# Sharing the product of SSM state and q between VectorE and GpSimd in a two-layer decoder

## The chip, the cores and the metric

One core of a Trainium2 chip runs the whole program. The metric is the time on the device in microseconds, from a single launch; lower is better. TensorE (PE) does matrix products, VectorE (DVE), ScalarE (ACT) and GpSimd (POOL) the elementwise work, SyncE (SP) starts transfers. Products of matrices land in PSUM; GpSimd works on SBUF alone in this kernel.

## What is computed

A decoder of two layers over x of 16 batches x 64 tokens x 128. Layer 0: causal attention (16 heads, rotary), cross attention on a context, a mixture of 8 experts with the top 2 of each token. Layer 1: a selective state space model in the place of self attention, a wide masked cross attention (8 heads), and a block of attention and a top-1 mixture of experts. A layer norm follows each part. The change is in the state space model, which in the form of this kernel reads:

```python
# per batch, over 64 tokens t; 256 inner channels, 16 states n
x, z   = split(h @ in_proj.T);  x = silu(causal_conv4(x))
low, k, q = split(x @ x_proj.T)                # 64, 16, 16 columns
u      = 1 / (1 + exp(-max(dt, -80)) + sum_n k[n]**2)     # dt from low
decay  = 1 - u * k[n]**2                       # per channel, state, token
drive  = (x * u) * k[n]
state[n, t] = decay[n, t] * state[n, t-1] + drive[n, t]
y[t]   = sum_n state[n, t] * q[n, t] + D * x[t]
out    = (y * silu(z)) @ out_proj.T
```

## The kernel before

The 1,024 tokens are split into two streams of 512 (8 batches), A (stream 0) and B (stream 1 in the code), which are independent: each has its own SBUF tiles and four PSUM banks, `W[s][:, 0..3, :]`. Every engine has one program, which is a generator of steps for each stream; the order in which an engine takes steps of A and of B is written out as a string of 0 and 1 per engine (`PE_TURNS`, `ACT_TURNS`, `DVE_TURNS`, `POOL_TURNS`, `SP_TURNS`, lines 27 to 43), and `in_turns` (L275) plays it. An engine takes its steps strictly in this order, so a step that waits holds back whatever stands behind it, of both streams. Semaphores of each stream link the engines.

Stages of a stream in order: first attention, cross attention, router and first mixture of experts (`MOE0`: for each expert `gate`, `up` and `gain` matmuls, SiLU on ScalarE, products on VectorE at L843 and L850, `down0`), the state space model, the wide cross attention, the last attention, the last mixture of experts, whose rows are sorted through DRAM.

Ahead of the states stand, for each stream, convolution and z matmuls (L1212 to L1221), the projection to low, k and q (L1224), dt (L1229), the sum of squares (L1234), on VectorE the copy of k and q (L858), a floor (L865), the denominator (L871), its reciprocal (L876) and the product x * u (L879). Channels lie on the 128 partitions in two halves c, tokens on the free axis, so a state is a tile of 128 x 2 x 512. Then for each of 16 states n:

- TensorE spreads the row k[n]**2 over the partitions into bank 1 (`kk_psum`), later k[n] into the same bank (`k_psum`), and q[n] into bank 0 (`q_psum`), with a matmul of 512 columns in bf16 (`spread`).
- VectorE multiplies u with bank 1 into `decays(s, n)` (L886, 128x1008), ScalarE makes 1 minus that (L582).
- ScalarE copies k[n] from bank 1 to SBUF (`key_copies`, L590), GpSimd makes the drive in `states(s, n)` (L439, 128x1024).
- VectorE scans (L900, 128x1024) in place and multiplies the state with q[n] read from bank 0 (L905, 128x1024, both halves c).
- TensorE adds the product to banks 2 and 3 with an identity matrix (L1262, the trace gives it as L1013, the helper `mm`), which frees the state's buffer (`y_psum`). There are two buffers of states, decays and key copies.

The decay of state n + 2 stands behind the product of state n in VectorE's order. The spread of q[n] waits for the product of state n - 1 (`state_used`). After state 15 come the skip term (L912), the product with z (L917), the output projection, its residual and a norm.

Of the kernel before, what the change touches and what calls it, by code (L numbers as in the profile page):

```python
# [26 lines left out]
PE_TURNS = ("000111010001010110100010101111000001111010001011101000101110100010111010001011011100001010100000"  # L27
    "000000000000000000000000011000010110000000001011111110100000100111111101111101001101010001010001"
    "101100010000101110001010001010001000010000100001000010110000011000111100101111111100111111111111"
    "111011111111111101111111110101110111010110111111000010100010110100000101111001011111110101001000"  # L30
    "0000010010001000000000000001011110110111111111111111111111111111")
ACT_TURNS = ("010001011100001101110001101000111100001111000011110000111011001001000011000000001100001101010000"
    "001010110000110000110000100100001010001001001101010011111001111111111111111111110101011001101100"
    "00110001011100100101100111111110000100001001000000000000011111101011111111011111111111")
DVE_TURNS = ("000010111100001110010011000011100111001100001111110000001110011100000011111001110000001111100111"
    "000000111110011100110000111111000000000000000000000010111110001111111111000111111000000000000111"
    "000001000011100011100111001010010000101100000011010000001010011110000000000000001101011110010111"
    "111011111101111110110111111101010101011111100100110011100000011100011111100000011110000110011111"
    "100001110000100111100000010000000110001111111111011011001111110111111101110000011111000011111111"
    "11")  # L40
POOL_TURNS = ("010100000011111001100000000000000000000111000001111111101101111111111001111000011111100001111000"
    "111")
SP_TURNS = ("0011101001001001111")


def columns(*pairs):
    at, n = {}, 0
    for name, width in pairs:
# [24 lines left out]
        "dt_floored", "denominator", "xgain_ready", "decay_raw", "state_used", "y_ready", "dve_step",  # L73
# [25 lines left out]
def post_norm_decoder(nc, a, out):  # L99

    with ExitStack() as ctx:
# [59 lines left out]
        OWNERS = two("OWNERS", [1, 16], I32)  # L161
        SPLITS = two("SPLITS", [96, 4, TOK], BF16)
# [109 lines left out]
        def states(s, n):  # L272
            return KMF[s][:, 4 + 2 * (n % 2):6 + 2 * (n % 2), :]
# [82 lines left out]
        def _(pool):  # L356
            def steps(s):
# [108 lines left out]
        def _(act):  # L466
# [8 lines left out]
            def steps(s):  # L475
# [165 lines left out]
        def _(dve):  # L641
            def steps(s):
# [253 lines left out]
                for n in range(DSTATE):  # L896
                    dve.wait_ge(sem["decay_ready"][s], n + 1)
                    dve.wait_ge(sem["drive_ready"][s], n + 1)
                    state = states(s, n).rearrange("p c t -> p (c t)")
                    step(nc.vector.tensor_tensor_scan(state, decays(s, n).rearrange("p c t -> p (c t)"), state, 0.0,  # L900
                                                      ALU.mult, ALU.add))
# [109 lines left out]
        def _(pe):  # L1011
# [3 lines left out]
            def steps(s):  # L1015
# [224 lines left out]

                pe.wait_ge(sem["parts_placed"][s], 1)
                spread(0, 1, SPK[s], "kk_psum")
                yield True
                for n in range(DSTATE):
# [11 lines left out]
                    else:  # L1256
                        pe.wait_ge(sem["state_used"][s], n)
                    spread(16 + n, 0, SPL[s], "q_psum")
                    yield True
                    if n >= 1:  # L1260
                        for c in range(2):
                            i = mm(W[s][:, 2 + c, :], ident, states(s, n - 1)[:, c, :], start=(n == 1), stop=False)  # L1262
                        i.then_inc(sem["y_psum"][s], 1)
                        yield True
                pe.wait_ge(sem["state_used"][s], DSTATE)
                for c in range(2):
                    i = mm(W[s][:, 2 + c, :], ident, states(s, DSTATE - 1)[:, c, :], start=False)
                i.then_inc(sem["y_psum"][s], 1)
                yield True
# [241 lines left out]
```

## Time and profile before

| | |
|---|---|
| Time, median of 3 runs | 636.7 us (635.28 to 637.53) |
| Profiled execution: time, span | 636.31 us, 634.5 us |
| TensorE busy | 498.7 us (79%) |
| VectorE busy | 395.5 us (62%) |
| ScalarE busy | 241.2 us (38%) |
| GpSimd busy | 155.2 us (24%) |
| Mean granted TensorE clock | 0.825 |

The span runs from the first to the last instruction. Busy time counts neither waits between engines nor the start of transfers; a TensorE instruction's end is modelled. The shares are means over stages with different limits: attention and experts are mostly TensorE's, the stage of the states is another matter, and the end consists of a chain of short steps and transfers.

### The profile page before, as it was taken

To read this page: it belongs to the slowest core of one execution; us is meant where nothing else is said; L and a number is where in the kernel's file an instruction comes from. 1 tells how busy PE (TensorE), PEld (TensorE's weight loads), DVE (VectorE), ACT (ScalarE), POOL (GpSimd) and SP (SyncE) were. 2 spreads that over 40 slices of the span, in tenths; PEclk is the share of its full clock that TensorE was granted. 3 is DMA by queue.
4 is the path that set the end of the run, shared out by engine and by line. 5 is a ranking of instruction groups with operands and counts; after the bars stand their busy time and mean duration, and the time that the engine had idled before them with its cause. 6 is when DMAs were issued, how large, how long until landed. Compare 5 with 4: busy or idle time off the path is not lost.

```text
span 634.5 us, 8681 instructions
## 1 busy us (share of the span) xinstructions
PE 498.7 (79%) x3526; PEld 306.6 (48%) x3526; DVE 395.5 (62%) x618; ACT 241.2 (38%) x362; POOL 155.2 (24%) x122
## 2 busy tenths in 40 slices
PE   6687879898799999789698457667858676698970
PEld 3456467777555455344343112223424555576750
DVE  2963574644552435799878998998957735342231
ACT  3444453333432135333334323332434553453331
POOL 1020300000100003254647465443330022012203
PEclk9987775655799999899897688987789966598985
DMA  8940000000000000000510000100010000102111
GB/s 301 420 166 2 2 1 2 1 2 1 1 1 0 1 0 1 0 1 2 196 70 0 0 0 1 35 1 0 1 36 2 2 1 18 46 18 79 47 34 45
DMA packets 12630, 24.33 MB, mean 38 GB/s; under 512 B 1168, under 2 KB 8464, under 8 KB 12048
## 3 DMA queue, kind: packets, MB, share of 16 engines
q1 hardware_dynamic: 12080, 22.74, 10.0%
q0 software_dynamic: 512, 1.05, 0.5%
q8 instruction: 28, 0.46, 0.3%
q14 instruction: 10, 0.08, 0.0%
HBM read 21.30 MB, written 3.93 MB: 40 GB/s over the span
## 4 chain that ended last, share of the span: by engine, by line
PE 55%; DVE 26%; issue 6%; ACT 6%; DMA 3%; POOL 3%; SPq 0%; DVEq 0%; ACTq 0%; POOLq 0%
PE banks L1013 46%; PE banks L1028 6%; DVE KM L900 6%; DVE KM L905 4%; DVE MX L676 3%; DVE BIG L679 3%; ACT BIG L484 3%; DVE KM L886 2%; ACT X L502 1%; DVE BIG L876 1%; PE banks L1019 1%; PE banks L1371 1%; DVE ST L655 1%; POOL OH L457 1%; DMA OH<-late_y_rows,PLACES 1%
## 5 line engine op out<-in xcount | busy, mean ns | idle before, releaser
L439 POOL TENSOR_TENSOR KM<-V,BIG 128x1024 f32<-128x1024 f32 x32 | 87.3, 2732 | 100.6 <-ACT V L590 100.6
L1013 PE MATMUL banks<-KM,second 128*128 128x512 f32 x128 | 76.6, 729 | 4.4 <-DVE KM L905 4.4
L1013 PE MATMUL banks<-moe,BIG 128*128 128x128 f32 (+1 forms) x476 | 76.6, 310 | 3.3 <-DVE BIG L999 2.6
L391 POOL TENSOR_TENSOR RS<-VE,minus_half 128x4 f32<-128x4 f32 x16 | 16.3, 1020 | 254.1 <-DVE VE L665 254.1
L900 DVE TENSOR_TENSOR_SCAN KM<-KM 128x1024 f32<-128x1024 f32 x32 | 75.1, 2352 | 3.9 <-POOL KM L439 3.9
L1013 PE MATMUL banks<-SPLITS,select_b 96*128 96x512 bf16 (+1 forms) x112 | 44.9, 422 | 41.5 <-DVE KM L905 23.1
L1013 PE MATMUL banks<-V,BIG 128*64 128x18 f32 (+2 forms) x1152 | 54.7, 240 | 19.1 <-ACT BIG L484 19.0
L1013 PEld LDWEIGHTS banks<-V,BIG 128*64 128x64 f32 x1152 | 51.1, 183 | 33.1 <-ACT BIG L484 30.4
L484 ACT COPY BIG<-banks 128x1024 f32<-128x1024 f32 x36 | 36.3, 1012 | 76.1 <-PE banks L1028 76.1
L1028 PE MATMUL banks<-second,BIG 128*128 128x128 f32 x288 | 55.0, 354 | 13.0 <-ACT BIG L480 13.0
L1013 PEld LDWEIGHTS banks<-moe,BIG 128*128 128x128 f32 x476 | 59.0, 195 | 12.8 <-issue 11.3
L676 DVE TENSOR_REDUCE MX<-banks 128x16 f32<-128x1024 f32 (+1 forms) x36 | 43.9, 1218 | 33.5 <-PE banks L1013 33.5
L1013 PEld LDWEIGHTS banks<-SPLITS,select_b 96*128 96x128 bf16 (+1 forms) x112 | 11.0, 102 | 92.3 <-DVE KM L905 32.6
L590 ACT COPY V<-banks 128x512 f32<-128x512 f32 x32 | 18.6, 585 | 96.7 <-PE banks L1013 96.7
L1028 PEld LDWEIGHTS banks<-second,BIG 128*128 128x128 f32 x288 | 43.9, 182 | 17.1 <-ACT BIG L480 15.7
L480 ACT ACTIVATE BIG<-BIG 128x1024 f32<-128x1024 f32 x36 | 38.0, 1058 | 26.9 <-DVE BIG L679 26.8
L679 DVE TENSOR_TENSOR BIG<-banks,MX 128x1024 f32<-128x1024 f32 x36 | 44.0, 1222 | 1.0
L1013 PEld LDWEIGHTS banks<-KM,second 128*128 128x128 f32 x128 | 28.7, 228 | 31.3 <-issue 23.5
L886 DVE TENSOR_TENSOR KM<-banks,BIG 128x1008 f32<-128x1008 f32 x32 | 38.3, 1200 | 8.7 <-PE banks L1013 8.7
L850 DVE TENSOR_TENSOR BIG<-banks,BIG 128x512 f32<-128x512 f32 x32 | 22.0, 687 | 31.1 <-PE banks L1013 24.6
L905 DVE TENSOR_TENSOR KM<-KM,banks 128x1024 f32<-128x1024 f32 x32 | 38.9, 1217 | 0.8
L544 ACT ACTIVATE BIG<-banks 128x512 f32<-128x512 f32 x32 | 19.0, 597 | 52.1 <-PE banks L1013 52.1
(174 smaller groups left out, 687.5 us busy)
## 6 DMA issues: line engine op xcount, KB each, us to landing
moe<-in_w_dram SPq DMA_DIRECT2D x8, 512.0 KB, 11.4
KM<-in_ctx_keys_dram SPq DMA_DIRECT2D x2, 1024.0 KB, 16.3
moe<-in_w2b_dram SPq DMA_DIRECT2D x4, 512.0 KB, 7.8
late_x_rows<-in_zeros_dram SPq DMA_DIRECT2D x2, 704.0 KB, 19.3
V<-in_ones_at_dram SPq DMA_DIRECT2D x2, 576.0 KB, 7.3
V<-in_ctx_values_dram SPq DMA_DIRECT2D x2, 576.0 KB, 17.0
mid<-in_mid_dram SPq DMA_DIRECT2D x1, 1128.0 KB, 9.4
V<-in_wide_values_dram SPq DMA_DIRECT2D x2, 544.0 KB, 3.6
```

What stands on the lines that cost most here:

```text
L439: nc.gpsimd.tensor_tensor(states(s, n), key_copies(s, n).unsqueeze(1).broadcast_to([P, 2, TOK]), XU[s], ALU.mult).then_inc(sem["drive_read ...
L480: nc.scalar.activation(probs(s, c), probs(s, c), ACT.Exp, scale=scale).then_inc(sem["probs_ready"][s], 1)
L484: nc.scalar.copy(probs_t(s, c), W[s][:, 2 * c:2 * c + 2, :].rearrange("p a b -> p (a b)")).then_inc(sem["probsT_ready"][s], 1)
L544: nc.scalar.activation(moe_act(s, e, c), W[s][:, AT0[what] % 3, :], ACT.Silu).then_inc(sem["act_ready"][s], 1)
L676: step(nc.vector.tensor_reduce(mx, sc, AX.X, ALU.max))
L679: nc.vector.tensor_tensor(probs(s, c).rearrange("p (a h k) -> p a h k", a=2, k=keys), sc, mx.unsqueeze(3).broadcast_to([P, 2, heads, keys] ...
L850: nc.vector.tensor_tensor(moe_hidden(s, e, c), W[s][:, AT0[what] % 3, :], moe_act(s, e, c), ALU.mult).then_inc(sem["hidden_ready"][s], 1)
L886: nc.vector.tensor_tensor(decays(s, n).rearrange("p c (b t) -> p c b t", t=64)[:, :, :, 1:64], W[s][:, 1:2, :].rearrange("p c (b t) -> p c ...
L900: step(nc.vector.tensor_tensor_scan(state, decays(s, n).rearrange("p c t -> p (c t)"), state, 0.0, ALU.mult, ALU.add))
L905: nc.vector.tensor_tensor(states(s, n), states(s, n), W[s][:, 0:1, :].broadcast_to([P, 2, TOK]), ALU.mult).then_inc(sem["state_used"][s], 1)
L1013: return nc.tensor.matmul(out_, lhsT, rhs, start=start, stop=stop, skip_group_check=True)
L1028: i = nc.tensor.transpose(flat[:, j * P:j * P + P], probs(s, c)[:, j * P:j * P + P], ident)
```

## The change

VectorE's product with q covers only half c = 0; GpSimd does half c = 1, in a new step behind the drive of the next state. Both read q from SBUF: ScalarE copies bank 0 to `q_rows(s, n)`, which takes turns between two tiles that are free in this stage, `XT` and `R`. The spread of q waits for that copy and not for the product. States have three buffers (a new tile `THIRD`), so a drive waits for the add of three states before. TensorE's add of a half waits for the engine that made it. All five strings of turns are new. The hunks below are, in order: the buffers, GpSimd, ScalarE, VectorE, TensorE.

```diff
         def states(s, n):
-            return KMF[s][:, 4 + 2 * (n % 2):6 + 2 * (n % 2), :]
+            return THIRD[s][:, :, :] if n % 3 == 2 else KMF[s][:, 4 + 2 * (n % 3):6 + 2 * (n % 3), :]
+
+        def q_rows(s, n):
+            return R[s][:, :, :].rearrange("p a b -> p (a b)") if n % 2 else XT[s][:, :]
...
-                for n in range(DSTATE):
-                    pool.wait_ge(sem["kb_ready"][s], n + 1)
-                    if n == 0:
-                        pool.wait_ge(sem["xgain_ready"][s], 1)
-                    if n >= 2:
-                        pool.wait_ge(sem["y_psum"][s], n - 1)
-                    nc.gpsimd.tensor_tensor(states(s, n), key_copies(s, n).unsqueeze(1).broadcast_to([P, 2, TOK]),
-                                            XU[s], ALU.mult).then_inc(sem["drive_ready"][s], 1)
-                    yield True
+                for n in range(DSTATE + 1):
+                    if n < DSTATE:
+                        pool.wait_ge(sem["kb_ready"][s], n + 1)
+                        if n == 0:
+                            pool.wait_ge(sem["xgain_ready"][s], 1)
+                        if n >= 3:
+                            pool.wait_ge(sem["y_psum"][s], n - 2)
+                        nc.gpsimd.tensor_tensor(states(s, n), key_copies(s, n).unsqueeze(1).broadcast_to([P, 2, TOK]),
+                                                XU[s], ALU.mult).then_inc(sem["drive_ready"][s], 1)
+                        yield True
+                    if n >= 1:
+                        pool.wait_ge(sem["scanned"][s], n)
+                        pool.wait_ge(sem["q_copied"][s], n)
+                        nc.gpsimd.tensor_tensor(states(s, n - 1)[:, 1, :], states(s, n - 1)[:, 1, :],
+                                                q_rows(s, n - 1), ALU.mult).then_inc(sem["second_used"][s], 1)
+                        yield True
...
+                def q_copy(n):
+                    act.wait_ge(sem["q_psum"][s], n + 1)
+                    if n >= 2:
+                        act.wait_ge(sem["first_used"][s], n - 1)
+                        act.wait_ge(sem["second_used"][s], n - 1)
+                    nc.scalar.copy(q_rows(s, n), W[s][:, 0, :]).then_inc(sem["q_copied"][s], 1)
+                    yield True
+
                 for n in range(DSTATE):
                     yield from key_copy(n)
                     yield from one_minus(n)
+                    yield from q_copy(n)
...
-                    previous()
-                    dve.wait_ge(sem["q_psum"][s], n + 1)
-                    nc.vector.tensor_tensor(states(s, n), states(s, n), W[s][:, 0:1, :].broadcast_to([P, 2, TOK]),
-                                            ALU.mult).then_inc(sem["state_used"][s], 1)
+                    dve.wait_ge(sem["scanned"][s], n + 1)
+                    dve.wait_ge(sem["q_copied"][s], n + 1)
+                    nc.vector.tensor_tensor(states(s, n)[:, 0, :], states(s, n)[:, 0, :], q_rows(s, n), ALU.mult
+                                            ).then_inc(sem["first_used"][s], 1)
...
+                def add_state(n):
+                    for c in range(2):
+                        pe.wait_ge(sem[("first_used", "second_used")[c]][s], n + 1)
+                        i = mm(W[s][:, 2 + c, :], ident, states(s, n)[:, c, :], start=(n == 0), stop=(n == DSTATE - 1))
+                    i.then_inc(sem["y_psum"][s], 1)
+                    yield True
...
-                        pe.wait_ge(sem["state_used"][s], n)
+                        pe.wait_ge(sem["q_copied"][s], n)
                     spread(16 + n, 0, SPL[s], "q_psum")
```

The turns, decoded, in the stage of the states (VectorE): before, A's states alternate with B's products of the experts 4 to 7 and then B's states with A's wide attention; after, B's experts come ahead of A's first scan, and from A's scan 3 and B's scan 0 on each state of A is followed by one of B. GpSimd, ScalarE and TensorE alternate in the same way. In the attention and expert stages ahead of it B stands a little further behind A than before.

## Rows read from the trace of the kernel before

**Rows 1.** The page, busy tenths of VectorE in 40 slices of the span

```profile
DVE  2963574644552435799878998998957735342231
```

**Rows 2.** Busy time by stretch: us of each engine (instructions), TensorE's clock, DMA

```profile
268.00:406.00 138.00, 105.29 (x279) 43.37 (x277) 127.49 (x96) 49.64 (x68) 74.37 (x35) 0.85 0.09 31
406.00:467.00 61.00, 41.63 (x233) 19.71 (x234) 54.73 (x59) 20.88 (x30) 26.28 (x13) 0.86 0.02 9
...
150.00:171.00 21.00, 15.69 (x120) 12.11 (x119) 9.21 (x49) 10.57 (x20) 2.42 (x4) 0.74 0.00 1
```

**Rows 3.** Groups by line, 267 to 467 us: count, busy us, mean ns, idle before

```profile
L900 DVE TENSOR_TENSOR_SCAN KM<-KM 128x1024 f32<-128x1024 f32 x32 | 75.1, 2352 | 3.9 <-POOL KM L439 3.9
...
L905 DVE TENSOR_TENSOR KM<-KM,banks 128x1024 f32<-128x1024 f32 x32 | 38.9, 1217 | 0.8
...
L886 DVE TENSOR_TENSOR KM<-banks,BIG 128x1008 f32<-128x1008 f32 x31 | 37.1, 1200 | 8.7 <-PE banks L1013 8.7
...
L590 ACT COPY V<-banks 128x512 f32<-128x512 f32 x31 | 18.0, 585 | 95.3 <-PE banks L1013 95.3
```

**Rows 4.** Timeline of VectorE: start us, duration us, instruction

```profile
267.82 2.28 DVE L900 TENSOR_TENSOR_SCAN KM<-KM 128x1024 f32<-128x1024 f32 x1
...
340.37 1.54 DVE L861 TENSOR_TENSOR QT<-OH 32x512 f32<-32x512 f32 x1
...
370.76 4.32 DVE L900 TENSOR_TENSOR_SCAN KM<-KM 128x1024 f32<-128x1024 f32 x1
```

**Rows 5.** Timeline of GpSimd, same columns (x2: two in a row)

```profile
268.45 3.81 POOL L439 TENSOR_TENSOR KM<-V,BIG 128x1024 f32<-128x1024 f32 x1 [0.85 <-ACT V L590]
...
339.02 2.35 POOL L439 TENSOR_TENSOR KM<-V,BIG 128x1024 f32<-128x1024 f32 x1 [3.06 <-ACT V L590]
...
366.68 6.25 POOL L439 TENSOR_TENSOR KM<-V,BIG 128x1024 f32<-128x1024 f32 x2 [2.55 <-ACT V L590]
...
372.88 4.35 POOL L439 TENSOR_TENSOR KM<-V,BIG 128x1024 f32<-128x1024 f32 x1
```

**Rows 6.** Single lines: shortest, median and longest in ns, first and last start

```profile
L905 DVE TENSOR_TENSOR KM<-KM,banks x32: 1205/1220/1222, 270.1 to 465.6; 128x1024 f32<-128x1024 f32 x32
...
L364 POOL TENSOR_TENSOR XB<-X,rows x2: 1272/1277/1282, 11.6 to 13.7; 128x512 f32<-128x512 f32 x2
...
L924 DVE TENSOR_TENSOR R<-OH,X x2: 691/692/693, 457.4 to 502.0; 128x512 f32<-128x512 f32 x2
```

**Rows 7.** Timeline of VectorE, experts and preparation of A's states

```profile
194.28 0.69 DVE L850 TENSOR_TENSOR BIG<-banks,BIG 128x512 f32<-128x512 f32 x1 [3.67 <-PE banks L1013]
...
200.02 0.69 DVE L850 TENSOR_TENSOR BIG<-banks,BIG 128x512 f32<-128x512 f32 x1 [3.67 <-PE banks L1013]
...
224.25 0.69 DVE L712 TENSOR_TENSOR R<-banks,X 128x512 f32<-128x512 f32 x1 [1.27 <-PE banks L1013]
...
251.72 6.55 DVE L876 RECIPROCAL BIG<-BIG 128x1024 f32<-128x1024 f32 x1
```

**Rows 8.** Timeline of TensorE: A's convolution, its z, two adds of a state

```profile
231.97 7.20 PE L1013 MATMUL banks<-PADX,winj 128*128 128x512 f32 x16
...
239.00 1.88 PE L1013 MATMUL banks<-PADX,mid 128*128 128x512 f32 x4
...
370.01 1.88 PE L1013 MATMUL banks<-KM,second 128*128 128x512 f32 x4
...
376.79 3.62 PE L1013 MATMUL banks<-KM,second 128*128 128x512 f32 x4
```

**Rows 9.** Timeline of VectorE: skip term of A and B, q copy of A and B

```profile
405.88 1.40 DVE L912 SCALAR_TENSOR_TENSOR BIG<-BIG,first,banks 128x512 f32<-128x512 f32 x2
...
470.37 1.41 DVE L912 SCALAR_TENSOR_TENSOR BIG<-BIG,first,banks 128x512 f32<-128x512 f32 x2 [1.57 <-PE banks L1013]
...
479.83 0.69 DVE L931 COPY QT<-banks 128x512 f32<-128x512 f32 x1 [1.43 <-PE banks L1013]
...
519.94 0.69 DVE L931 COPY QT<-banks 128x512 f32<-128x512 f32 x1 [0.42 <-PE banks L1013]
```

More of the change, by code:

```diff
@@ L25 @@
 DTR = 64
[L27 to L39, printed above, removed]
+PE_TURNS = ("000111010001010110001000111111000001110100100101001010100010101101001010101101011010010100000000"
+    "001011010000001010011111101010110100100000010110101101001101010101111111011011111110110110100000"
+    "111101100010100000010000111111000011110000111100001111000011110000111100001111000011110000111100"
+    "110011000011001100111100011110011011111001100100110100011010000000001010111001011111110100100000"
+    "0100000100100100000000000000010111111111111111111111111111111111")
@@ new lines @@
+ACT_TURNS = ("010001011100000111110001101000101001010001011100010110101011100001001010111001110011000011010111"
+    "110101000001100110110100010000101000111111000111000111000111000111000111000111000111000111001011"
+    "000110100111000111111010110000110010101100001000011010011111111000001000001001000000000000111011"
+    "1111111011111111111111")
+DVE_TURNS = ("000010111100001110010011000011001001100001111111110000001100100100001100110011000101110000110001"
+    "101111000011001100111100001100000000000000000011010001110001111111111111001111011111010011111100"
+    "000011101001101111011000011111111100000001101000110001010010111001011001011001011001011001011001"
+    "011001011011101011000110001010011010011100100001111100011000111100000000011110011000011110011000"
+    "000111000000001111100000010000000110001111111111000111100111111011111111110000011100100111111111"
@@ L40 @@
     "11")
-POOL_TURNS = ("010100000011111001100000000000000000000111000001111111101101111111111001111000011111100001111000"
-    "111")
-SP_TURNS = ("0011101001001001111")
+POOL_TURNS = ("010100000011111001100011100000000010011101110101011001100110011001100110011001100110011001100110"
+    "01011100111110000111100001111000111")
+SP_TURNS = ("0011101001000101111")
 def columns(*pairs):
@@ L72 @@
         "logits_read", "top_diff", "gates_split", "gain_ready", "hidden_ready", "kq_ready",
-        "dt_floored", "denominator", "xgain_ready", "decay_raw", "state_used", "y_ready", "dve_step",
+        "dt_floored", "denominator", "xgain_ready", "decay_raw", "scanned", "first_used", "second_used", "q_copied", "y_ready", "dve_step",
         "probs_ready", "probsT_ready", "headsT_ready", "normed", "xT_ready", "top_exp", "gT_ready", "act_ready",
@@ L161, in post_norm_decoder @@
         OWNERS = two("OWNERS", [1, 16], I32)
+        THIRD = two("THIRD", [P, 2, TOK])
         SPLITS = two("SPLITS", [96, 4, TOK], BF16)
@@ L899, in steps @@
                     state = states(s, n).rearrange("p c t -> p (c t)")
-                    step(nc.vector.tensor_tensor_scan(state, decays(s, n).rearrange("p c t -> p (c t)"), state, 0.0,
-                                                      ALU.mult, ALU.add))
+                    nc.vector.tensor_tensor_scan(state, decays(s, n).rearrange("p c t -> p (c t)"), state, 0.0,
+                                                 ALU.mult, ALU.add).then_inc(sem["scanned"][s], 1)
                     yield True
-                    previous()
-                    dve.wait_ge(sem["q_psum"][s], n + 1)
-                    nc.vector.tensor_tensor(states(s, n), states(s, n), W[s][:, 0:1, :].broadcast_to([P, 2, TOK]),
-                                            ALU.mult).then_inc(sem["state_used"][s], 1)
+                    dve.wait_ge(sem["scanned"][s], n + 1)
+                    dve.wait_ge(sem["q_copied"][s], n + 1)
+                    nc.vector.tensor_tensor(states(s, n)[:, 0, :], states(s, n)[:, 0, :], q_rows(s, n), ALU.mult
+                                            ).then_inc(sem["first_used"][s], 1)
                     yield True
@@ L1260, in steps @@
                     if n >= 1:
[L1261 to L1269, printed above, removed]
+                        yield from add_state(n - 1)
+                yield from add_state(DSTATE - 1)
                 pe.wait_ge(sem["y_ready"][s], 1)
```

## Prediction, made before the change was run

> **What bounds the kernel now.** I read the page first, then busy time by stretch, then the groups by line, then the timelines of single engines. The page has VectorE at 7 to 9 tenths from the 17th slice to the 29th [rows 1]: that is the stage of the SSM states. By stretch, VectorE works 127.5 of 138 us between 268 and 406 and 54.7 of 61 us until 467, TensorE 105.3 and 41.6, GpSimd 74.4 and 26.3 [rows 2]. So VectorE is the bound there, and it works on four kinds of instruction per state and stream: the decay (1.20 us), the scan (2.35 on average), the product with q (1.22), and whatever the other stream needs [rows 3]. In the turns before, stream 0 (A below) runs its 16 states beside stream 1's (B's) first mixture of experts, then B its 16 beside A's next attention. A's first scan starts at 267.8 [rows 4], its skip term at 405.9, B's at 470.4 [rows 9].
>
> **How two engines share the states.** The second thing to see is that GpSimd and VectorE do not run freely side by side. GpSimd's drive product needs 2.35 us when no scan runs. The one issued at 268.45, in the scan of 267.82 to 270.10, needs 3.81 and ends at 272.26, 2.16 us after the scan's end [rows 4, 5]. The other way: GpSimd's second product of the pair from 366.68 ends at 372.93; the scan issued at 370.76 lasts 4.32 instead of 2.28 and ends at 375.08, 2.15 later; the next GpSimd product, issued at 372.88, ends at 377.23, 2.15 after that scan [rows 4, 5]. So one has the other wait out its whole instruction, in turns, and the waiting one then needs some 0.15 to 0.2 us less than alone. It is not only the scan: VectorE's 32x512 product of two SBUF tiles at 340.37 lasts 1.54 us, until 341.91, 0.54 after GpSimd's product of 339.02 ended [rows 4, 5]. VectorE's products with one operand in PSUM never stretch: all 32 of L905 lie between 1.205 and 1.222 us [rows 6]. For this pair of engines I call the operations that exclude each other "exclusive".
>
> **The change, step by step.**
>
> 1. VectorE's product with q goes from 128x1024 (1.22) to 128x512 of two SBUF tiles, 0.69 by the sum of heads and X [rows 6]: 32 x 0.53 = 17 us less work. But its second operand leaves PSUM, so it becomes exclusive. The trace has no such product of this size against GpSimd. Bounds: 0.69 alone, 0.54 behind a GpSimd instruction (the 32x512 row; the partitions should not matter), and up to the whole 2.35 of a drive in waiting.
>
> 2. GpSimd gets the other half: 32 products of 128x512, 1.28 each [rows 6], 41 us more, exclusive too; by the saving above 1.1 behind VectorE.
>
> 3. ScalarE copies q: 32 x 0.585 (the key copy, same shape, [rows 3]) = 19 us on an engine that works 50 of 138 us there [rows 2]. Hidden; it is made one state ahead, since q's bank no longer waits for the product but for the copy. With that the wait of q's matmul for VectorE's product goes; TensorE is not the bound there, so I count nothing. If ScalarE's cover went, 0.6 us per state would lie on the path.
>
> 4. The third state buffer lets the drive run one state further ahead. GpSimd before is ready and VectorE hardly waits for it, so it frees little by itself. Worth 0; it serves the new overlap.
>
> 5. The turns. Decoding both strings over the steps: before, A's states ran beside B's experts; after, B's experts are finished before A's convolution ends its matmuls, and from A's fourth scan on the streams alternate state by state. The repeating order is VectorE: scan A, q half B, decay B, q half A, decay A, scan B; GpSimd: drive A, q half A, drive B, q half B; TensorE: add A, key A, squared key A, q A, and the same for B. The semaphore behind a GpSimd q half is waited for by TensorE's add, and behind that are queued the key matmuls of both streams, the key copies and so the drives: each engine's queue now goes through both streams within one state. SP's string only moves one of A's steps (its stores) ahead of a B row store near the end, and the wait for the expert weights of the last stage comes earlier, not later: nothing.
>
> **The length of a pair of states.** Without exclusion VectorE would need 2 x (2.28 + 0.69 + 1.20) = 8.3 us per pair. With it: two scans 4.3 to 4.6, two VectorE halves 1.1 to 1.4, two drives 4.3 to 4.7, two GpSimd halves 2.2 to 2.6, one after another: 11.9 to 13.3. The decays (no exclusion) fit beside GpSimd. Walked through in the order above from a scan B at 0: it ends at 2.3; scan A is already at the head and takes 2.2 more, to 4.5; GpSimd's half of B, waiting for scan B's semaphore, comes then, to 5.55; VectorE's half of B to 6.1; drive A to 8.3 (decay B beside it); half of A on VectorE to 8.8, on GpSimd to 9.9; the decay A ends at 9.95, the drive B is just issued before it and holds the next scan until 12.2. So 12.1 per pair, 6.05 per state. For that the drive must be ready in time: after the half comes the add (four matmuls, 1.88 us at the high clock, 3.62 at the low one [rows 8]), a key matmul of 0.4 and a copy of 0.6: 3.1 or 4.8 us. Drive B has 3.8 us (6.1 to 9.9). At the low clock that is 1 us late and the scan goes first. Range of a pair: 11.3 (more handovers than I count) to 13.5.
>
> The Trainium skill (SBUF — State Buffer, Who interferes with whom) has a VectorE instruction with two SBUF inputs contend with a GpSimd instruction that reads SBUF, and one with at most one SBUF input not. The rows of this case agree on both; by it the q half is exclusive, as I take it, and only without the rule would a pair come down to the 8.3 above.
>
> **The sum, on the profiled span of 634.5.** Head: at A's residual after its experts, 224.25, B stands at its second expert, 6.8 to go. An expert takes 5.74 us (200.02 less 194.28) [rows 7]: 39 us. A's four transposes and its convolution's matmuls, 7.2 us [rows 8], go between, 8 together: B's experts end at 271, less what the new stagger saves earlier. TensorE idles 5.3 us of the 21 between 150 and 171 [rows 2], where both streams end their attention together; after the change one fills the other's gap: I take 6 with what lies ahead of it, 0 to 12. So 265. From A's z matmuls, at 239.0 before [rows 8], to its first scan at 267.8 [rows 4] it was 28.8 us: x_proj and dt, a reciprocal of 6.55 at 251.72 [rows 7], product, decay, key copy, drive, and some 4.5 us in which B's experts held VectorE and TensorE. Those are gone, and 24.3 is left. 3 for B's dt floor, which stands ahead of A's first scan in VectorE's order and needs matmuls that come after A's first key. First scan of A: 292, against 267.8, 24 to 25 later. Then A's scans 0 to 3 with B's denominator, reciprocal, product and decays in between: 2.3+0.7+1.1, 1.2+6.6, 4, 1.3, 2.3+4 = 23. Then 12 pairs of 12.1 = 145: A's last scan at 461, its skip term at 466 after two halves and the add, against 405.9. B's last scans go on at 6 us each to about 486, its skip term at 489, against 470.4.
>
> Tail: in both orders the last third is the same from one point on: A's residual of the last attention, then B's q. What leads there is A's q copy, at 479.8 before [rows 9]. B's way from skip to q copy took 49.6 us (470.4 to 519.9), some of it behind A's turns; I take 46 for A: 512, 32 later. B has 17 us less distance to A, so part of the interleaving in A's last attention is already done: 3 back, 0 to 17 as bounds. 634.5 + 32 - 3 = 663.5. The time before is 636.31 for this execution, 636.7 as median: 29 more gives 665.3 to 665.7; the head's savings are more likely under- than overrated, so I say **664 us**, 4.3% slower.
>
> **Rivals.**
>
> - The new halves do not exclude each other (only scan and drive do, which the rows show at full size). Then a pair is two scans, two drives and something of 0.5: 9.3 us; 12 x 2.8 = 34 us less: **630**, faster by 1%. It decides from a pair of 9.7 on, since 29/12 = 2.4. For it: no row of the half size. Against it: 340.37. Without any exclusion 8.3 per pair, **618**; the rows speak against that.
> - The add is the bound: TensorE's low clock holds through the states, the add takes 3.62 and the drives come late behind it. A pair then is 13.5 to 14: 12 x 1.7 = 20 more, **684**. For it: both adds in [rows 8], TensorE's work per pair is only some 6 of 12 us. Against it: the granted clock before is 0.85 in that stretch [rows 2].
> - The tail gives back all of the 17 us by which B comes nearer to A: 664 - 14 = **650**. Against it: the order of VectorE still puts all of A's last attention before B's.
>
> The Trainium skill (Perfetto Trace Analysis, Optimizing Scalar/DVE Operations) allows moving work to GpSimd when VectorE is saturated, as it is here, and adds that between those two it might not help; the first half alone would end with the 618 above.
>
> **Chances.** Forecast 0.62, low clock 0.15, tail 0.11, halves not exclusive 0.09, no exclusion 0.03. The range that leaves out 2 in 10: 640 to 686; the forecast's own is 652 to 676 (pairs of 11.3 to 13.1 alone give 654 to 676). Faster by over 0.3% 0.12, within 0.3% 0.03, slower 0.85. (0.3% is about what a measurement of this kernel can tell from no change.)
>
> **What the profile after should show.** VectorE's busy time up, not down, though it has less work: its q halves mostly 0.55 to 3 us, not 0.69, and scans of over 4 us. GpSimd's drives mean over 3 us. VectorE and GpSimd each nearly fully busy while two streams alternate, with a pair every 12 us. First scan at about 290, B's last at about 485. Adds of 1.9 us. I am wrong if scans come closer than 10 us per pair, if the halves stay at 0.69 beside a running drive, or if the first scan is before 280.

## The result and the profile after

The changed kernel takes 688.5 us (median of 4 runs, 688.31 to 691.32) against 636.2 for the kernel before in the same comparison: a ratio of 1.084, 95% interval 1.0805 to 1.0871. The forecast was 664 us, the range 640 to 686. The direction is right, the time is 24 us above the forecast and 2.5 above the range. The profiled execution has a span of 689.5 us, and the prediction's sum for the span was 663.5.

The page of the changed kernel: busy time of each engine, then tenths in 40 slices of the span, to be laid beside [rows 1].

```profile
PE 525.9 (76%) x3526; PEld 310.6 (45%) x3526; DVE 432.8 (63%) x618; ACT 258.6 (38%) x394; POOL 244.8 (36%) x154
...
DVE  3844474555543252689999999999785645434141
...
POOL 1020200000000000467999999899521001203202
PEclk9967775765999999875676756786797757589996
```

VectorE was given less to do and is busy 37 us longer (395.5 before). GpSimd is busy 90 us longer, where 32 products of 1.28 us alone [rows 6] would be 41. For ten slices VectorE stands at nine tenths or more, and in nine of them GpSimd stands at eight or more. By stretch the same (columns as in [rows 2]):

```profile
300.00:420.00 120.00, 77.47 (x129) 22.74 (x128) 119.86 (x61) 46.62 (x65) 113.23 (x44) 0.66 0.00 0
420.00:490.00 70.00, 44.19 (x93) 15.73 (x92) 69.78 (x36) 20.52 (x30) 63.17 (x24) 0.76 0.03 8
```

VectorE idles 0.4 of 190 us, where [rows 2] still show 10.5 and 6.3 in their two stretches. The groups by line from 299 to 510 us say what it does there (L921 is the scan, L926 VectorE's half of the product, L445 the drive, L451 GpSimd's half):

```profile
L921 DVE TENSOR_TENSOR_SCAN KM<-KM 128x1024 f32<-128x1024 f32 x22 | 71.0, 3256 | 4.0 <-POOL KM L445 4.0
...
L926 DVE TENSOR_TENSOR KM<-KM,R 128x512 f32<-128x512 f32 x12 | 20.0, 1667 | 0.1
...
L445 POOL TENSOR_TENSOR KM<-V,BIG 128x1024 f32<-128x1024 f32 x21 | 71.3, 3398 | 6.1 <-ACT V L602 6.1
...
L451 POOL TENSOR_TENSOR KM<-KM,R 128x512 f32<-128x512 f32 x12 | 27.8, 2320 | 2.2 <-DVE KM L921 2.2
```

The scan is at 3.26 us instead of 2.35 [rows 3], and half the product costs VectorE 1.63 us on average over all 32, more than the whole did (1.22). One pair of states (A and B) in the steady stretch, VectorE first, then GpSimd (start, duration, instruction; x2 is two in a row):

```profile
374.57 6.52 DVE L921 TENSOR_TENSOR_SCAN KM<-KM 128x1024 f32<-128x1024 f32 x2
381.02 2.77 DVE L926 TENSOR_TENSOR KM<-KM,XT 128x512 f32<-128x512 f32 x1
383.71 1.20 DVE L907 TENSOR_TENSOR KM<-banks,BIG 128x1008 f32<-128x1008 f32 x1
384.83 0.68 DVE L926 TENSOR_TENSOR KM<-KM,R 128x512 f32<-128x512 f32 x1
385.43 1.20 DVE L907 TENSOR_TENSOR KM<-banks,BIG 128x1008 f32<-128x1008 f32 x1
386.54 3.32 DVE L921 TENSOR_TENSOR_SCAN THIRD<-KM,THIRD 128x1024 f32<-128x1024 f32 x1
```

```profile
375.70 3.25 POOL L451 TENSOR_TENSOR KM<-KM,XT 128x512 f32<-128x512 f32 x1
378.91 4.33 POOL L445 TENSOR_TENSOR THIRD<-V,BIG 128x1024 f32<-128x1024 f32 x1
383.20 1.72 POOL L451 TENSOR_TENSOR KM<-KM,XT 128x512 f32<-128x512 f32 x1
384.88 2.83 POOL L445 TENSOR_TENSOR THIRD<-V,BIG 128x1024 f32<-128x1024 f32 x1
387.68 3.24 POOL L451 TENSOR_TENSOR KM<-KM,R 128x512 f32<-128x512 f32 x1
```

Read them side by side. GpSimd's half of 375.70 waits out a scan and ends at 378.95; the other scan waits for it and ends at 381.09; the drive of 378.91 waits for that one and ends at 383.24; VectorE's half of 381.02 waits for the drive and ends at 383.79. In this list nothing overlaps but the decays (L907), which read u and PSUM. The pair repeats every 11.97 us (374.57 to 386.54). TensorE's add in it:

```profile
383.84 3.78 PE L1034 MATMUL banks<-KM,second 128*128 128x512 f32 x4 [2.22 <-DVE KM L926]
```

Now the stations at which the prediction had put its numbers, VectorE's timeline again: B's residual after the experts, the first scan of A, scan 3, A's last scan (473.89, the second of the two from 469.54), the skip term of A and B, the q copy of A and B (as [rows 4, 7, 9] have them before):

```profile
272.09 0.69 DVE L733 TENSOR_TENSOR R<-banks,X 128x512 f32<-128x512 f32 x1 [4.50 <-PE banks L1034]
...
299.93 4.15 DVE L921 TENSOR_TENSOR_SCAN KM<-KM 128x1024 f32<-128x1024 f32 x1
...
327.70 5.49 DVE L921 TENSOR_TENSOR_SCAN KM<-KM 128x1024 f32<-128x1024 f32 x2
...
469.54 7.63 DVE L921 TENSOR_TENSOR_SCAN KM<-KM 128x1024 f32<-128x1024 f32 x2
...
473.89 3.28 DVE L921 TENSOR_TENSOR_SCAN KM<-KM 128x1024 f32<-128x1024 f32 x1
...
477.21 2.65 DVE L926 TENSOR_TENSOR KM<-KM,R 128x512 f32<-128x512 f32 x1
479.78 1.75 DVE L926 TENSOR_TENSOR KM<-KM,XT 128x512 f32<-128x512 f32 x1
...
482.57 2.28 DVE L921 TENSOR_TENSOR_SCAN KM<-KM 128x1024 f32<-128x1024 f32 x1
484.76 1.38 DVE L933 SCALAR_TENSOR_TENSOR BIG<-BIG,first,banks 128x512 f32<-128x512 f32 x2
...
508.87 1.41 DVE L933 SCALAR_TENSOR_TENSOR BIG<-BIG,first,banks 128x512 f32<-128x512 f32 x2
...
536.43 0.69 DVE L952 COPY QT<-banks 128x512 f32<-128x512 f32 x1 [3.27 <-PE banks L1034]
...
577.26 0.69 DVE L952 COPY QT<-banks 128x512 f32<-128x512 f32 x1
```

From the first scan to B's skip term it is 208.9 us, against 202.6 before; but before, that stretch also held B's experts 4 to 7 and A's wide attention. These now lie ahead of it (first scan 32 us later) and behind it (B's skip to the end 180.6 us instead of 164.1). 6 + 32 + 16.5 is the 55 us of the two spans.

### The profile page after: what moved, and what is told of

It is laid out like the page before. It is cut to its first block, busy times and chain, and to the rows that moved or that the text cites. A ratio compares the mean times of both kernels' runs of the same rounds, so it can differ in the third digit from the quotient of the medians.

```text
span 689.5 us, 8803 instructions
## 1 busy us (share of the span) xinstructions
PE 525.9 (76%) x3526; PEld 310.6 (45%) x3526; DVE 432.8 (63%) x618; ACT 258.6 (38%) x394; POOL 244.8 (36%) x154
## 4 chain that ended last, share of the span: by engine, by line
PE 48%; POOL 19%; DVE 13%; issue 10%; ACT 6%; DMA 3%; SPq 0%; POOLq 0%; ACTq 0%; DVEq 0%
PE banks L1034 39%; POOL KM L445 8%; PE banks L1049 7%; POOL KM L451 3%; POOL THIRD L445 3%; DVE MX L697 3%; DVE BIG L700 3%; ACT BIG L492 2%; ACT BIG L496 2%; POOL THIRD L451 1%; DVE ST L676 1%; PE banks L1040 1%; DVE KM L921 1%; DMA KM<-late_x_rows 1%; POOL OH L469 1%
## 5 line engine op out<-in xcount | busy, mean ns | idle before, releaser
L1034 PE MATMUL banks<-KM,second 128*128 128x512 f32 x88 | 64.5, 865 | 33.4 <-DVE KM L926 26.0
L445 POOL TENSOR_TENSOR KM<-V,BIG 128x1024 f32<-128x1024 f32 x22 | 74.1, 3368 | 15.1 <-ACT V L602 15.1
L1049 PE MATMUL banks<-second,BIG 128*128 128x128 f32 x288 | 58.5, 372 | 24.9 <-ACT BIG L492 24.7
L921 DVE TENSOR_TENSOR_SCAN KM<-KM 128x1024 f32<-128x1024 f32 x22 | 71.0, 3256 | 4.0 <-POOL KM L445 4.0
L1049 PEld LDWEIGHTS banks<-second,BIG 128*128 128x128 f32 x288 | 47.4, 193 | 33.4 <-ACT BIG L492 31.9
L1034 PEld LDWEIGHTS banks<-KM,second 128*128 128x128 f32 x88 | 20.9, 258 | 63.8 <-DVE KM L926 33.2
L1034 PE MATMUL banks<-THIRD,second 128*128 128x512 f32 x40 | 32.4, 949 | 13.4 <-DVE THIRD L926 11.0
L711 DVE RECIPROCAL RC<-banks 128x16 f32<-128x16 f32 (+1 forms) x36 | 8.3, 232 | 53.2 <-PE banks L1034 53.1
## 6 DMA issues: line engine op xcount, KB each, us to landing
moe<-in_w_dram SPq DMA_DIRECT2D x8, 512.0 KB, 11.2
```

The costliest lines, as they stand in the source:

```text
L1034: return nc.tensor.matmul(out_, lhsT, rhs, start=start, stop=stop, skip_group_check=True)
L1049: i = nc.tensor.transpose(flat[:, j * P:j * P + P], probs(s, c)[:, j * P:j * P + P], ident)
```

## The experiments

The theory was that exclusion between VectorE and GpSimd sets the length of a pair. The main rival was a ring through TensorE's queue: GpSimd's half, the add, the next key's matmul, its copy, the next drive. Ratios are against the kernel before.

**The parts alone, first set.** The change with the turns of before. GpSimd's halves stand behind the next drive, ScalarE's q copies behind the 1 minus:

```diff
 kernel after, but
-PE_TURNS, ACT_TURNS, DVE_TURNS, POOL_TURNS, SP_TURNS of after
+those of before, with the 32 new steps of GpSimd and ScalarE put in
```

> The whole change but with the turns of before: VectorE, TensorE and SyncE keep their strings, and the new steps of GpSimd and ScalarE are put right behind the drive and behind 1 minus decay. Theory (exclusion: a state costs 6.0 us of instructions of VectorE and GpSimd that shut each other out, whatever the order): before, scans of one stream came every 5.3 us beside the other's experts and every 5.5 us beside its attention, so 32 states get some 0.6 us longer, near 655 (648 to 665). Rival (only the new order costs, since it puts both streams' states behind all experts): within 5 us of before, 632 to 641. Rival (the split alone costs all of it): 680 to 690.

685.6 us, 1.075 (1.0703 to 1.0797): the last of the three cases, not the 655 of the theory. The split costs nearly all of it without the new order. Beside B's experts the scans come every 5.9 to 6.6 us (267.48, 274.08, 280.01, 286.58, 292.71), 6.3 on average, instead of 4.6 to 6.4 and 5.4 on average before (267.82, 272.99, 278.16, 283.78, 288.35, 294.70). GpSimd in that stretch:

```profile
288.77 2.35 POOL L445 TENSOR_TENSOR KM<-V,BIG 128x1024 f32<-128x1024 f32 x1 [2.10 <-ACT V L602]
291.08 1.72 POOL L451 TENSOR_TENSOR KM<-KM,R 128x512 f32<-128x512 f32 x1
294.90 2.36 POOL L445 TENSOR_TENSOR THIRD<-V,BIG 128x1024 f32<-128x1024 f32 x1 [2.10 <-ACT V L602]
```

Each drive waits 2.1 us for a key copy, and the key's matmul stands in TensorE's queue behind an add that waited for the half of 291.08. Here the ring is closed.

The new turns and the third buffer, with the product as before:

```diff
-vector.tensor_tensor(state[:, 0], state[:, 0], q_rows, mult)   # and GpSimd's half, ScalarE's copy
+vector.tensor_tensor(state, state, W[s][:, 0:1, :] on both halves, mult)
-pe.wait_ge(q_copied, n)
+pe.wait_ge(first_used, n)      # one squared key of B one step earlier in TensorE's order
```

> The new turns and the third buffer with the product as before: VectorE multiplies both halves by q read from PSUM, no copy of q, no product on GpSimd (one matmul of B stands two steps earlier in TensorE's order, since q now waits for the product). Theory (exclusion): a pair of states is 9.3 to 10 us of VectorE instead of 11.97, twelve pairs and the ends are some 30 us shorter, so 655 to 662; what is left above before, some 20 us, is the price of the order. Rival (the order is the whole cost): 680 to 690. Rival (the order costs nothing, the split all): 634 to 640.

707.7 us, 1.108 (1.1000 to 1.1161), more than the full change and above all three cases. What the theory had left out is a wait. VectorE from 300 to 526 us (waiting instruction, what for, us in all, times, longest):

```profile
DVE KM L898 <- PE banks L1025: 32.6, 10, 5.0
```

and TensorE waits for VectorE's product (L917), which the q matmul and the add stand behind:

```profile
PE banks L1025 <- DVE KM L917: 49.5, 11, 7.0
```

GpSimd's half replaced by a memset of the same tile, so that nothing of GpSimd's but the drive reads SBUF against VectorE:

```diff
-nc.gpsimd.tensor_tensor(states(s, n - 1)[:, 1, :], states(s, n - 1)[:, 1, :], q_rows(s, n - 1), mult)
+nc.gpsimd.memset(states(s, n - 1)[:, 1, :], 0.0)
```

> As the changed kernel, but GpSimd's product of the second half is replaced by a memset of the same 128x512 tile: it writes and reads nothing, and half of y is left out. Theory (only instructions with two SBUF inputs on VectorE and reads on GpSimd shut each other out): the memset runs beside the scans, a pair falls by two products of 1.08, to 9.8, and the whole to 655 to 665; the memset is not stretched by a scan that runs beside it. Rival (any GpSimd instruction excludes the scan): the memset is stretched, and the time falls only by what the memset is shorter than the product, some 0.5 us x 24: 676 to 686.

679.3 us, 1.065 (1.0590 to 1.0704). The memset takes 0.52 us and is never stretched (514 to 529 ns over all 32), as it should be if only reads exclude each other; but of the 2.2 us that two halves take in a pair (26 in twelve) only 9 came back. The time is that of the rival, though not for its reason; a later run shows why.

The whole product on VectorE, but from ScalarE's copy in SBUF, no half on GpSimd, new turns:

```diff
-vector.tensor_tensor(state[:, 0], state[:, 0], q_rows, mult)   # and GpSimd's half
+vector.tensor_tensor(state, state, q_rows on both halves, mult)
```

> As the changed kernel, but VectorE multiplies both halves, 128x1024, by the copy of q in SBUF, and GpSimd's product is gone. Theory (exclusion): the product stays in the exclusive set, so a pair is 2 x (2.2 + 1.15 + 2.2) = 11.1 us against 11.97: 12 x 0.9 and the ends, 676 to 682. Rival (the length of the queues counts, not exclusion): VectorE has 9.3 us of work per pair as in the kernel with the turns alone, so the same time as that one, 655 to 662.

694.7 us, 1.088 (1.0829 to 1.0934), above both cases. VectorE is busy 80.00 of 80 us between 340 and 420 here, with GpSimd at 42.6; a pair is 13.07, where the excluding instructions alone add up to 11.1. VectorE waits out two drives per pair (the scan of 367.82 takes 4.37 us, the product of 372.11 takes 3.29), and its decays run while GpSimd waits for its next key copy. So that sum is a floor and not always the length. The time is 6 us above the changed kernel's, but the intervals overlap.

**The ring opened.** In the changed kernel the add of state n - 1 stands ahead of key n + 1. Moved back by one state:

```diff
                         spread(n + 1, 1, SPK[s], "kk_psum")
                         yield True
+                    if n >= 2:
+                        yield from add_state(n - 2)
...
                     spread(16 + n, 0, SPL[s], "q_psum")
                     yield True
-                    if n >= 1:
-                        yield from add_state(n - 1)
```

> The changed kernel with one step moved in TensorE's program: the two key matmuls of the next state stand ahead of the add of the last one (the add now lags by one state more, which the third buffer allows). There are two candidates for the bound of a pair of states in the changed kernel. Theory (exclusion): VectorE's and GpSimd's instructions follow one another without a gap, 12.0 us of work that can't overlap; the ring through TensorE's queue is not the limit, so a pair stays at 12.0 and the time within 5 us of the changed kernel's: 683 to 692. Rival (the ring drive, half on GpSimd, add, key, copy, drive): the move takes the add out of it, a pair falls to 10 to 11: 660 to 675.

690.0 us, 1.085 (1.0775 to 1.0924): no different from the change. The pair stays at 11.97, and the stretch (columns as in [rows 2]) has both engines without a gap:

```profile
340.00:420.00 80.00, 55.19 (x94) 18.88 (x95) 80.00 (x41) 29.38 (x41) 80.00 (x27) 0.71 0.00 0
```

So in the changed kernel the ring does not bind. The same hunk, on the kernel with the memset:

> The same move, with GpSimd's product replaced by a memset that reads nothing (half of y left out). With both limits away: theory (exclusion of two-input instructions against GpSimd's reads): scans 4.4, VectorE's halves 1.1 to 1.4, drives 4.3 to 4.7 remain exclusive, a pair of 9.8 to 10.4, 655 to 665, below the 679 of the kernel with the memset alone, whose pairs of 11.4 to 12 are held by the ring. Rival (something else holds the pair, VectorE's or TensorE's whole queue): 675 to 682 as before.

680.1 us, 1.069 (1.0603 to 1.0781). GpSimd is busy only 45.04 of 80 us, and yet a pair is 11.75 on average, not the 9.8 to 10.4 of the theory; the time is that of the rival:

```profile
366.01 2.35 POOL L445 TENSOR_TENSOR THIRD<-V,BIG 128x1024 f32<-128x1024 f32 x1 [2.57 <-ACT V L601]
370.57 0.53 POOL L451 MEMSET KM<- 128x512 f32 x1 [2.21 <-DVE KM L920]
371.63 3.21 POOL L445 TENSOR_TENSOR THIRD<-V,BIG 128x1024 f32<-128x1024 f32 x1 [0.53 <-ACT V L601]
```

```profile
366.28 6.41 DVE L920 TENSOR_TENSOR_SCAN KM<-KM 128x1024 f32<-128x1024 f32 x2
372.62 2.77 DVE L925 TENSOR_TENSOR KM<-KM,XT 128x512 f32<-128x512 f32 x1
```

The drive becomes ready just ahead of a scan (366.01 and 366.28) and just ahead of VectorE's half, so VectorE still waits out two drives per pair, and its decays run while GpSimd stands idle. What GpSimd gives up is won only where VectorE would have stood against it. The same hunk, on the new turns with the whole product from PSUM:

> The new turns alone (product of both halves on VectorE from PSUM, no copy of q, three buffers), 707.7 us, with the key matmuls ahead of the add. Theory (the pair of 13 to 14 us there is a ring: product, q matmul that waits for it, add, key, copy, decay, drive, product): without the add in it, some 2 to 3.6 us per pair less, 11 per pair, 670 to 680. If the ring goes entirely, 9.3 to 10 per pair: 650 to 660. Rival (TensorE's clock or the order itself): unchanged, 700 to 710.

676.5 us, 1.062 (1.0549 to 1.0689): 31 us under the same kernel with the ring closed (707.7). A pair takes 9.3 and 11.5 us in turns, 10.4 on average. Against it the split costs 13.5 us (690.0), and the new order 33 over the next kernel. That one is the kernel before with a third buffer and the add moved back:

> The kernel before with a third state buffer and the key matmuls ahead of the add, everything else and all turns as before. VectorE waits 8.7 us for the squared keys there and 3.9 for the drive. Theory (VectorE is the bound): at most these come back, 628 to 637. Rival (the ring matters there too, and each state waits for the add): 620 to 628.

643.9 us, 1.012 (1.0088 to 1.0156): 1.2% slower, small but outside the interval, and against both cases. The third buffer by itself:

```diff
-return KMF[s][:, 4 + 2 * (n % 2):6 + 2 * (n % 2), :]
+return THIRD[s][:, :, :] if n % 3 == 2 else KMF[s][:, 4 + 2 * (n % 3):6 + 2 * (n % 3), :]
...
-if n >= 2: pool.wait_ge(y_psum, n - 1)
+if n >= 3: pool.wait_ge(y_psum, n - 2)
```

> The kernel before with the third state buffer alone. Theory (the drive was never late by more than 3.9 us in all, the buffer frees nothing): 634 to 638. Rival (a drive that is let go a state earlier lands in front of a scan more often and holds VectorE up): 638 to 645; the kernel with buffer and keys ahead took 643.9.

637.9 us, 1.001 (0.9975 to 1.0041, 10 runs): nothing, as the prediction had it. The 1.2% belongs to the moved add; why it costs there was not looked into further.

**The old order again.** The whole product on VectorE from the copy, no half on GpSimd, turns of before:

> The turns of before and the whole product on VectorE as before, 128x1024, but q comes from ScalarE's copy in SBUF (third buffer, no product on GpSimd). Only the second operand's place differs from the kernel before, and with it the exclusion. Theory: VectorE's product waits for drives and drives for it; VectorE was busy 127.5 of 138 us, so a part of 32 x up to 2.2 us shows: 645 to 660. Rival (no exclusion for products, and the copy frees q's bank a state earlier): 630 to 637.

664.1 us, 1.041 (1.0353 to 1.0472). The edit of the product is the one shown above for the new turns (q_rows on both halves). One operand of it has gone from PSUM to SBUF, by ScalarE's copy, and with the third buffer costing nothing that is worth 26 us (664.1 against 637.9), 4 more than the theory allowed. The split of the product costs another 21.5 in this order (685.6). VectorE's product, then the GpSimd drive beside it:

```profile
344.43 3.19 DVE L921 TENSOR_TENSOR KM<-KM,XT 128x1024 f32<-128x1024 f32 x1
```

```profile
343.80 2.73 POOL L445 TENSOR_TENSOR THIRD<-V,BIG 128x1024 f32<-128x1024 f32 x1 [2.91 <-ACT V L598]
```

The product waits for the drive's end at 346.53 and needs 1.09 us more. All 32 products are busy for 69.4 us here (24.7 + 24.7 + 11.2 + 8.8), where [rows 3] had 38.9: 30.5 us more.

The split in the old order, with the keys ahead:

> The split with the turns of before, 685.6 us, with the key matmuls ahead of the add. In that kernel a scan came every 6.1 us while B's experts ran, which is just the ring drive 2.3, half 1.7, add's second part 1.1, key 0.4, copy 0.6. Theory (ring): without the add the pace falls to that of the exclusive work or of VectorE, 5.3 to 6.0 us, and the time to 655 to 675. Rival (exclusion alone sets the pace also there): 680 to 688.

675.9 us, 1.062 (1.0545 to 1.0687), 1 above the range of the theory: 10 us less than with the ring closed, so the ring was part of that kernel's loss, not most of it.

**The operand in PSUM.** Split, new order and keys ahead, with VectorE's half from PSUM and GpSimd's from the copy (the add is moved as above, and ScalarE's copy no longer waits for VectorE's half):

```diff
-nc.vector.tensor_tensor(states(s, n)[:, 0, :], states(s, n)[:, 0, :], q_rows(s, n), ALU.mult
+nc.vector.tensor_tensor(states(s, n)[:, 0, :], states(s, n)[:, 0, :], W[s][:, 0, :], ALU.mult
...
                         pe.wait_ge(sem["q_copied"][s], n)
+                        pe.wait_ge(sem["first_used"][s], n)
```

> Keys ahead of the add, as in the run before it of that kind, and VectorE's half of the product reads q from PSUM instead of ScalarE's copy (the spread of the next q waits for that half again). Theory: an instruction of VectorE with one operand in PSUM does not exclude GpSimd's. The halves of VectorE are then 0.69 us, never stretched, and drop out of the sum that the two engines share: two scans and two drives of 2.15, two halves of GpSimd of 1.1 make 10.8 instead of 12.0 per pair. 12 pairs and the lead-in give 14 to 16 us: 674 to 678. Rival: what excludes is the engine's use of SBUF at all, so the halves stretch as before and the pair stays at 12.0: 687 to 692. Second rival: the spread of q, which waits for the half again, comes late and holds GpSimd's half: pair of 11.3 or more, 682 to 686, with halves of 0.69.

678.6 us, 1.066 (1.0617 to 1.0711), 11.4 less than with the half from SBUF. One line's instructions over the whole run (shortest, median, longest in ns):

```profile
L925 DVE TENSOR_TENSOR KM<-KM,banks x22: 654/672/689, 301.6 to 492.4; 128x512 f32<-128x512 f32 x22
```

against the same line with q from SBUF (the changed kernel):

```profile
L926 DVE TENSOR_TENSOR KM<-KM,R x12: 661/1416/2844, 316.1 to 503.6; 128x512 f32<-128x512 f32 x12
```

Beside running drives, none of the 32 is stretched. GpSimd of one pair:

```profile
373.04 4.33 POOL L445 TENSOR_TENSOR THIRD<-V,BIG 128x1024 f32<-128x1024 f32 x1
377.33 1.27 POOL L451 TENSOR_TENSOR KM<-KM,XT 128x512 f32<-128x512 f32 x1
378.56 2.35 POOL L445 TENSOR_TENSOR THIRD<-V,BIG 128x1024 f32<-128x1024 f32 x1
380.86 3.26 POOL L451 TENSOR_TENSOR KM<-KM,R 128x512 f32<-128x512 f32 x1
384.09 4.34 POOL L445 TENSOR_TENSOR KM<-V,BIG 128x1024 f32<-128x1024 f32 x1
```

The pair is 11.05 us (373.04 to 384.09): GpSimd's own 7.3 (2 x 2.35, 2 x 1.28) and two waits of 2.0 for scans; the five from 345.96 to 401.56 average 11.1. The sum had given 10.8, and the gain is 11 us where 14 to 16 were expected, so the mechanism holds, with the size overrated. The kernel with the same order and the whole product from PSUM took 676.5, 2 us less with overlapping intervals: once VectorE's operand is in PSUM, the copies and the split together cost little, and gain nothing.

The ratios side by side (interval), which shows that the parts do not add up:

| order of turns, place of the add | whole product from PSUM | split, as changed |
|---|---|---|
| old, as it was | 1.001 (0.9975 to 1.0041) | 1.075 (1.0703 to 1.0797) |
| old, keys ahead | 1.012 (1.0088 to 1.0156) | 1.062 (1.0545 to 1.0687) |
| new, as it was | 1.108 (1.1000 to 1.1161) | 1.084 (1.0805 to 1.0871) |
| new, keys ahead | 1.062 (1.0549 to 1.0689) | 1.085 (1.0775 to 1.0924) |

In the old order the split costs 7.4%, or 4.9% with the ring open. In the new order it costs 2.2% with the ring open and saves 2.2% with the ring closed. The q matmul no longer waits for the product there, and half a product reaches the add sooner; that this is where the saving comes from is argued, no run separates it. No version beat the kernel before.

## Why the prediction was wrong, step by step

What binds was right. The steady pair was put at 12.1 us and is 11.97. From scan 3 at 327.7 to A's last scan at 473.89 it was put at 145 us and is 146.2. That the whole comes so close is in part luck: only six of the twelve steps of A in it are the steady pair of 11.97 (341.89 to 413.74); the others take from 7.7 to 19.2 us, 12.4 on average, where A's and B's steps do not follow each other in the repeating order. The handovers were right too: a scan or a drive that waits ends 2.1 to 2.2 us after the other engine, GpSimd's half 1.1, VectorE's 0.55; only GpSimd's half comes between the two scans and not behind them. Of what was named beforehand, VectorE's busy time is up, drives take 3.3 us on average, halves 0.66 to 2.84, and both engines are nearly full. The first scan (299.9, not about 290), B's last (500.3, not about 485) and the adds (3.78 us in the pair above, not 1.9) are not as named.

What failed is the sum around those twelve pairs. 26 us are missing between 663.5 and 689.5, and nearly all of them lie at four joints:

- **The stagger's saving, 7 us.** "Less what the new stagger saves earlier" was put at 6. B's residual after the experts comes at 272.09, where the sum without the saving said 271. The gap it was to fill is filled: from 150 to 171 us TensorE works 17.95 us on 169 matmuls, where [rows 2] had 15.69 on 120. But the changed kernel had made 86 matmuls fewer by 110 us, and at 172 it is still 29 behind. B's residual ahead of its router comes at 173.72, 11 us later than before (162.68), A's only 6 us earlier (150.45 for 156.46). (The counts mix sizes of matmul.) So what filled the gap was work left undone before it, and what still was left of B's attention ran after 172 us, where TensorE has no gap to give (52.9 of 53 us busy until 225). Kernel before (two lines), then after (three):

```profile
0.00:110.00 110.00, 86.20 (x1008) 61.34 (x1016) 63.69 (x108) 46.97 (x65) 13.63 (x24) 0.81 0.34 129
110.00:172.00 62.00, 52.28 (x574) 41.96 (x558) 31.41 (x81) 26.46 (x36) 2.42 (x4) 0.61 0.00 1
```

```profile
0.00:110.00 110.00, 84.54 (x922) 60.82 (x924) 58.26 (x100) 45.52 (x63) 13.78 (x24) 0.78 0.34 129
110.00:172.00 62.00, 52.42 (x631) 41.57 (x630) 34.78 (x79) 26.30 (x32) 1.22 (x2) 0.62 0.00 1
...
150.00:171.00 21.00, 17.95 (x169) 12.92 (x169) 12.09 (x44) 9.07 (x14) 1.22 (x2) 0.58 0.00 1
```

- **The lead-in, 4 us, and 1 ahead of it.** Scans 0 to 3 were put at 23.5 us by their terms, with a first scan of 2.3 and a half of 0.7; it is 27.8, with a first scan of 4.15. Exclusion was counted for the steady pairs and hardly here: besides the first scan's 1.9 us of waiting, the halves of 316.07 and 323.69 take 2.14 and 1.86 instead of 0.69.
- **The end of A's states, 6 us, and 1 in the pairs ahead of it.** "Skip term at 466 after two halves and the add" allowed 5 us from the start of the last scan; it is 10.9. That scan takes 3.28, as it waits, two halves stand behind it at 2.65 and 1.75, and then a decay and B's scan of 482.57, all ahead of A's skip in VectorE's order.
- **A's attention, 6 us.** From A's skip to its q copy 46 were taken, from the 49.6 of B's way before less 3.6 for A's turns in it; it is 51.7. The 3.6 did not come. Of the 2.1 on top, 1.9 are exclusion again: a step of A's norm on GpSimd, 0.20 us otherwise, waits out B's scan of 493.38, and A's next steps wait for it.

```profile
493.53 2.13 POOL L400 TENSOR_TENSOR NB<-NM,RS 128x4 f32<-128x4 f32 x1
```

The last 1.5 us are the tail's. The prediction took 3 back because B was to stand 17 us nearer to A; it stands no nearer (40.8 us between their q copies, 40.1 before), and the rest of the tail is 1.6 shorter (153.1 from A's q copy to the end; before 154.7).

7 + 1 + 4 + 1 + 6 + 6 + 1.5 is 26.5, which with the rounding of each makes the 26. So the failed steps are the credited saving and the three edges of the stage: the lead-in, the end of A's states, and A's attention behind them.

**The rivals.** That the halves do not exclude is refuted at the pair (11.97, not 9.3), and the kernel with VectorE's half from PSUM shows what freeing one of them gives: 11.05. The low clock came closest in time (684) but for a wrong reason: the granted clock is 0.66 and the add above takes 3.78 us, against the forecast's 1.9; yet a pair is 11.97, not 13.5, and moving the add back changes nothing. That the tail gives all of 17 us back is refuted by its 1.6, and the 17 themselves by the distance of the q copies. The rule of the Trainium skill (SBUF — State Buffer, Who interferes with whom), that a VectorE instruction with two SBUF inputs contends with a GpSimd instruction that reads SBUF, but not with one that only writes it, agrees in each case the runs give: 3.19 us for the product from SBUF beside a drive, never over 0.69 for the half from PSUM, 0.52 for the memset beside a scan. The third buffer costs nothing by itself, as said. No run has ScalarE's copies alone. What the copy brings with it, the second SBUF operand, costs 26 us of the 48 in the old order, and 11 come back in the new one when only that operand returns to PSUM.

## What to carry to other kernels

Before an operand is moved from PSUM to SBUF for a VectorE product, look for what GpSimd reads at that time. The sum of both engines' excluding instructions is then the least that a round can take. The changed kernel sat on it (11.97), and two variants lay above it (11.75 against 9.8 with the memset, 13.07 against 11.1 with the whole product from SBUF), as VectorE's other work then ran while GpSimd stood idle. Moving a part of such work to the other engine does not shorten the sum; here it went from 11.1 to 12.0. Apply such a price to the edges of a stage too, not only to its steady part, and count at an edge what stands ahead of the next step in each engine's order. And a gap that a new stagger fills is no saving until all the work ahead of it has been added up.

## What the runs showed of the hardware that was not expected

Busy time includes the wait for the other engine, so two engines at 80.00 of 80 us may each have only six or seven tenths of it in work: in the changed kernel the instructions of a pair, each at its length alone, make 8.3 us on VectorE and 7.3 on GpSimd, of 11.97. A memset on GpSimd runs at its 0.52 us beside a scan that reads two tiles, while a GpSimd product of only 128x4, 0.20 us alone, took 2.13 beside one. And the order in TensorE's queue can be worth more than any of the work: one add moved behind the next key gave 31 us in one kernel, 10 in another, 0 in the third, and cost 6 in the fourth; the last was not explained.
